# Last batch of a selective scan: B products on TensorE into PSUM, decay from ScalarE into SBUF

**Profiler page.** The page is one execution under the profiler, slowest core; times in us unless marked ns, Lnnn a source line. Parts: engine busy times, 40 slices in busy tenths (PEclk is TensorE's granted clock), DMA queues, the critical chain, the costliest instruction groups (busy, mean ns, idle before and its releaser), DMA issues. The chain is left out here.

```text
span 533.2 us, 7038 instructions
## 1 busy us (share of the span) xinstructions
PE 441.3 (83%) x2192; PEld 322.3 (60%) x2192; DVE 495.0 (93%) x474; ACT 372.6 (70%) x806; POOL 423.3 (79%) x221
## 2 busy tenths in 40 slices
PE   6989998789889999988994868988778645776896
PEld 5858666556656667655653655866657534765664
DVE  3779879999989999899999999999999999999994
ACT  1463756767987856576898966769988756885550
POOL 1025648999966658899977999997889999999992
PEclk9985999999999999999997999999998886868998
DMA  8628502565427990437006710002003512000003
GB/s 275 257 86 323 206 0 100 210 236 167 168 101 297 309 361 31 139 138 252 26 2 247 246 41 0 21 20 80 1 22 98 219 35 85 20 1 0 21 1 98
DMA packets 21332, 65.85 MB, mean 124 GB/s; under 512 B 2768, under 2 KB 3024, under 8 KB 19120
## 3 DMA queue, kind: packets, MB, share of 16 engines
q1 hardware_dynamic: 18192, 56.50, 30.3%
q0 software_dynamic: 2256, 8.13, 4.2%
q10 hardware_dynamic: 848, 0.79, 0.5%
HBM read 53.22 MB, written 12.19 MB: 123 GB/s over the span
## 5 line engine op out<-in xcount | busy, mean ns | idle before, releaser
L519 POOL TENSOR_TENSOR st<-st,cb 128x1024 f32<-128x1024 f32 x127 | 298.0, 2365 | 41.0 <-DVE st L830 31.9
L830 DVE TENSOR_TENSOR_SCAN st<-dA,st 128x1024 f32<-128x1024 f32 x128 | 290.2, 2277 | 4.3 <-ACT dA L620 4.0
L620 ACT ACTIVATE dA<-dl,ch 128x255 f32<-128x255 f32 x512 | 212.6, 465 | 64.5 <-DVE st L830 64.0
L1048 PE MATMUL yp<-cst,st 128*128 128x128 f32 x1024 | 137.6, 288 | 22.6 <-POOL st L519 22.6
L1048 PEld LDWEIGHTS yp<-cst,st 128*128 128x128 f32 x1024 | 123.5, 150 | 36.4 <-POOL st L519 29.5
L819 DVE TENSOR_TENSOR st<-wp,bb 128x1024 f32<-128x1024 f32 x104 | 124.8, 1200 | 2.5 <-DMA bb<-bc_by_state 1.2
L1045 PE MATMUL mp<-wg,xnt 128*128 128x512 f32 x128 | 60.1, 615 | 4.8 <-DVE ur L864 2.3
L1045 PE MATMUL mp<-shared,yd 128*128 128x256 f32 (+1 forms) x224 | 61.7, 429 | 1.1 <-DVE gt L1029 0.8
L1045 PE MATMUL mp<-shared,xgt 128*128 128x512 f32 x120 | 54.5, 597 | 2.8 <-DVE yr L1021 2.3
L510 POOL TENSOR_TENSOR st<-wsb,bb 128x1024 f32<-128x1024 f32 x24 | 56.8, 2367 | 0.0
L1045 PE MATMUL mp<-xnt,wu 128*128 128x256 f32 x224 | 50.5, 380 | 1.6 <-DVE fg L1029 1.6
(11 more groups left out here) (124 smaller groups left out, 400.6 us busy)
## 6 DMA issues: line engine op xcount, KB each, us to landing
shared<-in_exp_w SPq DMA_DIRECT2D x15, 1024.0 KB, 5.2
cb<-bc_by_state SPq DMA_DIRECT2D x16, 512.0 KB, 6.6
bb<-bc_by_state SPq DMA_DIRECT2D x15, 512.0 KB, 4.8
tokens_by_expert<-xr POOLq DMA_DIRECT2D x1, 3840.0 KB, 12.9
xg<-tokens_by_expert SPq DMA_DIRECT2D x15, 256.0 KB, 5.8
ebr<-in_exp_b SPq DMA_DIRECT2D x15, 256.0 KB, 6.0
expert_rows<-yr SPq DMA_DIRECT2D x15, 256.0 KB, 2.0
shared<-in_x SPq DMA_DIRECT2D x8, 256.0 KB, 8.4
```

Source lines behind the costliest of these rows:

```text
L519: nc.gpsimd.tensor_tensor(st[:, q % R_STATE, :], st[:, q % R_STATE, :], cb[:, c * CW:(c + 1) * CW], ALU.mult).then_inc(cm_done, 1)
L620: last = nc.scalar.activation(dA[q % 2][:, n * STEPS + 1:(n + 1) * STEPS], dl[:, i % R_DELTA, 1:STEPS], ACT.Exp, scale=ch[:, j, at:at + 1])
L830: nc.vector.tensor_tensor_scan(st[:, q % R_STATE, :], dA[q % 2][:, :], st[:, q % R_STATE, :], 0.0, ALU.mult, ALU.add).then_inc(scan_done, 1)
L1048: return nc.tensor.matmul(o, src, ident, is_transpose=True, start=start, stop=stop, skip_group_check=True)
```

**Old kernel.**

| | before |
|---|---|
| time, median of 3 | 537.73 us |
| the profiled execution | 534.96 us |
| its span | 533.2 us |
| VectorE (DVE) busy | 495.0 us (93%) |
| TensorE (PE) busy | 441.3 us (83%) |
| GpSimd (POOL) busy | 423.3 us (79%) |
| ScalarE (ACT) busy | 372.6 us (70%) |

**Computes.**

```python
xn = layernorm(x)
u, gate = split(xn @ W_in.T)                 # 1024 channels each
u = silu(causal_conv4(u) + conv_b)
dt, B, C = rmsnorm of the parts of u @ Wx.T  # 32, 16, 16 columns
delta = softplus(dt @ Wdt.T + dt_bias)
# step t, channel d, state n
state = exp(delta * A) * state + (delta * u) * B
y = sum over n of state * C
s = ((y + u * D) * silu(gate)) @ W_out.T
```

**Patch.** In batch 3 the chunks with c = 1 and c = 3 (the second and the fourth of each unit) are "crossed". For these TensorE computes the product of w and B: the stationary operand is w turned by a transpose (task WT, copied out by ScalarE in WA), the moving operand a diagonal matrix for each state and half of the steps, made by ScalarE from the identity and a column of B (BT, BC, BD). The diagonals lie in the parts of `bb` that held the spread B, which is then not loaded. The result lands in `dA[q % 2]` in PSUM, and ScalarE writes the decay of these chunks to SBUF, into the former bias buffer of the experts. The scan reads the decay from SBUF and the product from PSUM and writes `st`. Units 7 and 9 join the units whose second product is GpSimd's, and the step table is changed.

```diff
+CROSSED = {3: (1, 3)}
-POOLED_UNITS = (1, 3, 4, 5, 6, 8, 10, 11, 12, 13, 14, 16, 17, 18, 19, 21, 22, 23, 24, 26, 27, 29, 30, 31)
+POOLED_UNITS = (1, 3, 4, 5, 6, 7, 8, 9, 10, 11, 12, 13, 14, 16, 17, 18, 19, 21, 22, 23, 29, 31)
...
+    "BT": (89,),
+    "BC": (91,),
+    "BD": (95, 97),
+    "WT": (94, 100, 109, 118),
+    "WA": (96, 103, 110, 121),
...
+def crossed(q):
+    return q % CH in CROSSED.get(q // (CH * JT), ())
...
+        bt = sb("bt", [P, TB, STATES])
+        wt = (xgt[:, :, :].rearrange("p (u t) c -> p u t c", u=2), yr[:, :].rearrange("p (u t c) -> p u t c", u=2, t=TB))
+        decay = ebr[:, :, :].rearrange("p s h -> p (s h)")
...
@@ ScalarE, decay of chunk q
+                home = dA[q % 2]
+                if crossed(q):
+                    home = decay
+                    act.wait_ge(decay_cleared, 1)
+                    before = [k for k in range(q) if crossed(k)]
+                    if before:
+                        act.wait_ge(scan_done, before[-1] + 1)
+                elif q >= 2:
                     act.wait_ge(scan_done, q - 1)
...
-                    last = nc.scalar.activation(dA[q % 2][:, n * STEPS + 1:(n + 1) * STEPS], dl[:, i % R_DELTA, 1:STEPS],
+                    last = nc.scalar.activation(home[:, n * STEPS + 1:(n + 1) * STEPS], dl[:, i % R_DELTA, 1:STEPS],
...
+            def diagonals(b, c):
...
+                for tt in range(TB):
+                    for n in range(NC):
+                        at = NC * c + n
+                        made = nc.scalar.activation(diagonal(c)[:, tt, n, :], ident, ACT.Copy, scale=bt[:, tt, at:at + 1])
+                made.then_inc(diag_done, 1)
...
+                    if t[0] == "WA":
...
+                        nc.scalar.activation(wt[t[1] % 2], m.rearrange("p (u t c) -> p u t c", u=2, t=TB),
+                                             ACT.Copy).then_inc(freed["WT"], 1)
...
@@ VectorE
+            def crossed_scan(q):
+                dve.wait_ge(exp_done, q + 1)
+                dve.wait_ge(px_done, on_tensor(q + 1))
+                dve.wait_ge(nsum_done, q - R_STATE + 1)
+                nc.vector.tensor_tensor_scan(st[:, q % R_STATE, :], decay, dA[q % 2][:, :], 0.0,
+                                             ALU.mult, ALU.add).then_inc(scan_done, 1)
+                if q + 2 < CHUNKS and not crossed(q + 2):
+                    dve.wait_ge(scan_done, q + 1)
+                    nc.vector.memset(dA[q % 2][:, :].rearrange("p (n t) -> p n t", n=NC)[:, :, 0:1], 0.0
+                                     ).then_inc(px_cleared, 1)
...
-                    if q + 2 < CHUNKS and not pooled(q + 2):
+                    if q + 2 < CHUNKS and not pooled(q + 2) and not crossed(q + 2):
                         product(q + 2)
...
@@ TensorE
+            def products(q):
+                i, c = divmod(q, CH)
+                pe.wait_ge(diag_done, ordinal(("BD", i // JT, c)) + 1)
+                pe.wait_ge(freed["WT"], i // 2 - BP * min(CROSSED) + 1)
+                pe.wait_ge(scan_done, q - 1)
+                o = dA[q % 2][:, :].rearrange("p (n t) -> p n t", n=NC)
+                for n in range(0, NC, 2):
+                    for tt in range(TB):
+                        last = mm(o[:, n:n + 2, tt * P:(tt + 1) * P], wt[i // 2 % 2][:, i % 2, tt, :],
+                                  diagonal(c)[:, tt, n:n + 2, :], True, True)
+                last.then_inc(px_done, 1)
...
             for q, tasks in PLAN:
+                if q + 1 < CHUNKS and crossed(q + 1):
+                    products(q + 1)
```

More of the change, by code:

```diff
@@ L89 @@
 SUM = 2
-POOLED_UNITS = (1, 3, 4, 5, 6, 8, 10, 11, 12, 13, 14, 16, 17, 18, 19, 21, 22, 23, 24, 26, 27, 29, 30, 31)
-B_LOAD_AT = ((26, 28, 29, 29), (29, 30, 27, 29), (30, 31, 27, 31))
+POOLED_UNITS = (1, 3, 4, 5, 6, 7, 8, 9, 10, 11, 12, 13, 14, 16, 17, 18, 19, 21, 22, 23, 29, 31)
+B_LOAD_AT = ((26, 27, 29, 30), (29, 31, 28, 29), (27, 30, 28, 30))
 AT = {
[3 rows of a table removed]
[3 rows of a table added]
     "SU": (23, 23, 23, 23, 53, 53, 53, 53, 85, 85, 85, 85),
@@ L104 @@
     "XN": (25, 56, 89),
[12 rows of a table removed]
[12 rows of a table added]
     "CH": (3,),
[1 row of a table removed]
[1 row of a table added]
     "RO": (5,),
     "RP": (5,),
[1 row of a table removed]
[1 row of a table added]
     "XT": (11, 13, 16, 17, 23, 25, 27, 29, 32, 38, 41, 43, 46, 50, 53),
[4 rows of a table removed]
[4 rows of a table added]
     "SF": (61, 84, 109),
[10 rows of a table removed]
-}
-FIRST = ("UA", "OA", "G", "LG", "XM", "FG", "BE", "E", "CH", "DP", "DE", "XS", "X", "XR", "B", "OF", "D", "OL",
-         "XP", "OM", "XN", "UC", "XT", "BL", "OQ", "SU", "EV", "GA", "DX", "RO", "U", "RP", "DW", "T", "RT", "LN",
-         "SC", "O", "OP", "BA", "TA", "DM", "Y", "XA", "OR")
[15 rows of a table added]
+}
+FIRST = ("OA", "WA", "G", "LN", "FG", "XM", "E", "DE", "XS", "X", "B", "XR", "BE", "D", "XP", "BT", "UC", "UA",
+         "T", "XT", "OQ", "SU", "OL", "RO", "CH", "EV", "GA", "U", "SC", "O", "OP", "LG", "Y", "RP", "TA", "OF",
+         "WT", "DP", "BA", "DX", "DM", "RT", "XN", "BL", "BC", "DW", "XA", "OM", "OR", "BD")
 LAST = CHUNKS + SUM + 3
@@ L168, in tasks_of @@
         return [(kind,)]
+    if kind in ("BT", "BC"):
+        return [(kind, b) for b in CROSSED]
+    if kind == "BD":
+        return [(kind, b, c) for b in CROSSED for c in CROSSED[b]]
+    if kind in ("WT", "WA"):
+        return [(kind, BP * b + p) for b in CROSSED for p in range(BP)]
     if kind == "OQ":
@@ L204 @@
 ORDER = [t for _, ts in PLAN for t in ts]
-PE_KINDS = ("T", "U", "X", "XM", "D", "G", "RT", "XT", "E", "B", "O", "OP")
+PE_KINDS = ("T", "U", "X", "XM", "D", "G", "RT", "XT", "E", "B", "O", "BT", "WT", "OP")
 JOBS = [t for t in ORDER if t[0] in PE_KINDS]
@@ L217, with on_tensor @@
     BANK[_t], BEFORE_IN_BANK[_t], _had[_b] = _b, _had[_b], _t
+def crossed(q):
+    return q % CH in CROSSED.get(q // (CH * JT), ())
+def on_tensor(chunks):
+    return sum(map(crossed, range(chunks)))
 def pooled(q):
-    return q % CH == POOLED and q // CH in POOLED_UNITS
+    return q % CH == POOLED and not crossed(q) and q // CH in POOLED_UNITS
 def b_loads(b, c):
@@ L230, in on_vector @@
 def on_vector(chunks):
-    return chunks - on_gpsimd(chunks)
+    return chunks - on_gpsimd(chunks) - on_tensor(chunks)
 def on_gpsimd(chunks):
@@ L341, in ssm_moe_program @@
         freed = {n: sem(f"freed_{n}") for n in PE_KINDS[:-1] + ("LG", "BL")}
+        diag_done, px_done, decay_cleared, px_cleared = sem("diag_done"), sem("px_done"), sem("decay_cleared"), sem("px_cleared")
         cleared, zeroed, const_half = sem("cleared"), sem("zeroed"), sem("const_half")
@@ L361, in state, with diagonal @@
             return st[:, q % R_STATE, :].rearrange("p (n t) -> p n t", n=NC)
+        def diagonal(c):
+            return bb[:, c * CW:(c + 1) * CW].rearrange("p (t n s) -> p t n s", t=TB, n=NC)
         def bank(task):
@@ L406, in load_bc @@
                 if which == 0:
-                    if b:
+                    if c in CROSSED.get(b, ()):
+                        return
+                    if b and crossed(last):
+                        sp.wait_ge(px_done, on_tensor(last + 1))
+                    elif b:
                         sp.wait_ge(wb_done, on_vector(last + 1))
@@ L561, in _ @@
                             pool.wait_ge(pb_done, on_gpsimd(2 * CH * p))
+                        if (p - 1) // BP in CROSSED:
+                            pool.wait_ge(filled["WT"], p - BP * min(CROSSED))
                         nc.gpsimd.tensor_tensor(wsb[:, :], pair(dl, p, R_DELTA), pair(ur, p, R_U), ALU.mult).then_inc(w_done, 1)
@@ L615, in exps @@
                     act.wait_ge(delta_done, i // 2 + 1)
-                if q >= 2:
+                home = dA[q % 2]
[6 more added lines that the diff above has]
+                elif q >= 2:
                     act.wait_ge(scan_done, q - 1)
+                    if crossed(q - 2):
+                        act.wait_ge(px_cleared, on_tensor(q - 1))
                 for n in range(NC):
                     at = V_A + NC * c + n
-                    last = nc.scalar.activation(dA[q % 2][:, n * STEPS + 1:(n + 1) * STEPS], dl[:, i % R_DELTA, 1:STEPS],
+                    last = nc.scalar.activation(home[:, n * STEPS + 1:(n + 1) * STEPS], dl[:, i % R_DELTA, 1:STEPS],
                                                 ACT.Exp, scale=ch[:, j, at:at + 1])
@@ L657, in softplus_second_half @@
                 softplus_out(1, spx_done, spe_done, spl_done)
+            def diagonals(b, c):
+                last = CH * JT * b - CH + c
+                act.wait_ge(freed["BT"], list(CROSSED).index(b) + 1)
+                if crossed(last):
+                    act.wait_ge(px_done, on_tensor(last + 1))
+                elif c == POOLED:
+                    act.wait_ge(pb_done, on_gpsimd(last + 1))
+                    act.wait_ge(wb_done, on_vector(last + 1))
+                else:
+                    act.wait_ge(wb_done, on_vector(last + 1))
```

(41 more changed lines are left out.)

**Outcome.** Slower: a run takes 0.54% more time than it did.

The changed kernel takes 539.66 us (median of 20 runs, 537.73 to 543.91) against 536.84 us for the kernel before on the same chips (median of 20). The ratio is 1.0054 with a 95% interval of 1.0037 to 1.0071: slower by 0.5%. Forecast was a gain of 10 us.

What follows compares the result with a forecast made beforehand. The prediction took VectorE to set the pace, with GpSimd also full in the last batch. From 537.7 us it took 14.4 us off VectorE and gave back 4.2 us: 527.5 us, range 522.5 to 533.5.

Steps and rivals of the forecast that it cites:

- Which engine binds, and what leaves it: Last batch: VectorE and GpSimd both full; 14.4 us leaves VectorE, which sets the pace, and 14.2 us leaves GpSimd.
- The price of a product on TensorE, put at 0.9 us: Crossed chunks, last batch: four 256-column matmuls per chunk cost about 0.9 us, by fifteen such in 3.40 us.
- TensorE has room: Crossed chunks: added work lands on engines with room; matmuls have a scan and a product, 3.48 us, before needed.
- The 4.2 us given back for one late chunk, the start of the batch and TensorE's order: Last batch: about 2 us lost at chunk 121, another 2 us to diagonals on ScalarE and TensorE's order.
- The way to slower that the prediction named: Each of 16 crossed chunks over 1 us late through in-order TensorE and ScalarE queues, near 541 us; slower 0.09.
- The step table, taken as free: Whole kernel: the forecast sum, 537.7 - 14.4 + 4.2, has no term for the changed step table.
- the two products handed to GpSimd (units 7 and 9): Earlier units 7 and 9: two products go from VectorE to GpSimd, 2.4 us more off VectorE.

**Why the prediction was wrong.**

**The main cause.** The change slowed the kernel from 536.84 to 539.66 us because what VectorE was spared came back as waiting, most of it for TensorE. From the wait ahead of scan 97 to scan 127 VectorE was spared ten products, about 11.1 us (a step with a product of its own is 3.31 us from scan to scan, one without 2.20). But its idle time there rose from 1.3 to 13.9 us: 7.5 us ahead of six crossed scans (those whose product is TensorE's), each of which starts 0.09 us after that product ends, 1.6 us for another result of TensorE, and 4.6 us for a SiLU on ScalarE that the step table has too late. Behind the last scan VectorE took 12.0 us and not 7.9, as its last gate multiply waits 4.0 us for TensorE, and from 490.75 to 533.39 us the chain that sets the end is TensorE, with no gap over 0.12 us. With only a quarter of each product computed, all else unchanged, the kernel took 533.31 us, 6.4 us less: that is what the other three quarters cost on TensorE in this order of the queues.

The new step table costs 4.1 us by itself (540.92 us without any crossed chunk, ratio 1.0080, 1.0049 to 1.0111). With no crossed chunk it has the same two waits, 4.5 us for the SiLU and 4.9 us at the end, so the two costs overlap and can't be added. With that table the crossed chunks are worth 1.3 us by the medians, which the intervals don't separate from nothing; with the old one and the new tasks put in by hand they cost 11.6 us.

**Which engine binds, and what leaves it: right.** VectorE and GpSimd were both full in the last batch. VectorE's products fell from 104 to 92, 124.8 to 110.3 us on the page, 14.5 us against the forecast 14.4, and the crossed scan takes 2.28 us like any other.

**The price of a product on TensorE, put at 0.9 us: wrong by a factor of two.** It took 1.89 to 1.99 us in 14 of the 16 chunks. The prediction divided 3.40 us by fifteen records and took a record for a matmul; but each product matmul leaves two MATMUL records, so a product of four matmuls has eight. Over 16 chunks that is 32.8 us on TensorE in place of 14.

**"TensorE has room": the step that failed.** The prediction read room from the time allowed: a scan and a product, 3.48 us, from the earliest start of a product to its use. With 1.97 us taken, 1.5 us are left, and the product must still come to the head of TensorE's queue. Sixteen state sums (1.9 us, or 3.4 us at a granted clock of 0.53) or the sixteen records of an output projection (3.6 us) don't fit. Where nothing stood ahead, the product started 0.15 us after the scan it waits for, and its own scan was on time (chunks 103, 113, 115, 119, 125, 127). Where a block stood ahead it started 3.9 us late (105) or 5.0 us late (121, where ScalarE's copy of w, which ended at 501.59 us, would have let it start only 0.27 us sooner). Before the change such blocks waited too, from 420 to 532 us 14.5 us for the gate multiply and 12.1 us for GpSimd, but no scan waited for TensorE.

The Trainium skill's page "TensorE: Matmul & The Clock Gate" (section "Step-by-step: what each phase is for") says that matmuls stay in program order and that only weight loads are pulled ahead of running matmuls. The trace agrees: at chunk 121 the product's weight load starts at 501.67 us, 0.19 us ahead of its first matmul, and there and at chunk 105 the product runs behind the block queued ahead of it.

**The 4.2 us given back for one late chunk, the start of the batch and TensorE's order: right in kind, about a third of the true size.** The waits for results of TensorE came to 12.2 us: 7.5 ahead of crossed scans, 1.6 ahead of an output multiply and 3.1 more than before at the last gate multiply. The wait at chunk 121 was forecast at 2 us and came as 1.36 us ahead of the scan, with 1.56 us for an output multiply behind the same queue. The start of the batch cost 2.0 us (scan 97), as forecast by way of ScalarE: the product started 0.1 us after the copy of w, which stood behind eight diagonals (2.45 us) and a decay. Not foreseen were 2.3 us at 105, 1.0 us at 123, smaller waits at 101 and 111, and the queue at the end. The way to slower that the prediction named (TensorE's and ScalarE's queues in order) is what happened, though at some chunks and not at all sixteen.

**The step table, taken as free: wrong.** VectorE's output multiply at step 108 waits 4.6 us for a SiLU that ScalarE has at 109. That wait is there with or without crossed chunks, and with short products. Moving this entry back to 109 took 1.3 us off by the medians (538.39 us), which the intervals don't separate from nothing; in the traced execution, one of the three slowest of ten, TensorE then waited for the PSUM bank and scan 111 came 3.4 us late. For the two products handed to GpSimd (units 7 and 9) no gain shows in the trace: VectorE's waits from 160 to 260 us rose from 4.2 to 6.7 us, among them 1.4 us for GpSimd's product ahead of scan 37.

**What stays open.** Whether a table exists with which the crossed chunks pay, and how the loss divides between the table and the products where both bring the same wait. Six entries moved in the changed kernel took it to 537.38 us (ratio to before 1.0009, 0.9988 to 1.0031), level with the kernel before, with TensorE still the chain at the end.

**What to carry to other kernels.**

Work moved to an idle engine is free only if it also reaches the head of that engine's queue in time: take its duration and the longest block queued ahead of it, and set their sum against the time from its earliest start to its use. Read the share of busy time last; an engine that idles because nothing needs its results soon can become the bound once something does. A step table tuned as a whole is a change with a price of its own, so time it alone, and count how many records of the profile one call makes before a rate is taken from them.

**What the runs showed of the hardware.**

- Each fp32 matmul of a product leaves two MATMUL records: its four matmuls of 256 columns are the eight records in the timelines above, 1.89 to 1.97 us at full clock. The Trainium skill's page "FP8 and Floating Point Precision" (section "TensorE Precision Notes") gives true fp32 four passes through the array; an estimate from that page, four matmuls of 256 columns, four passes, at 2.4 GHz, is 1.71 us, and the trace is 11 to 15% above it.
- The same eight records took 3.63 us at 467.46 us. From 467.4 to 471.2 us the granted clock was 0.55, close to the 1.2 GHz level, after a stretch of 4.4 us in which TensorE was busy for 1.78 us. Around scan 105 sixteen state sums took 3.40 us at a granted clock of 0.53, and 1.91 us at full clock; TensorE had been idle for 3.84 us. In these places a wait on TensorE also lengthened the work behind it.
- VectorE's last multiply by C, both inputs in SBUF, has two halves. The first started at 523.32 us, while GpSimd's multiply ran from 522.22 to 524.56 us, and took 1.79 us; the second, alone, took 0.68 us. The Trainium skill's page "SBUF — State Buffer" (section "Who interferes with whom") says that a VectorE instruction with two SBUF inputs contends with a GpSimd instruction that reads SBUF, and this trace agrees. In each of the eight kernels traced, the first half takes longer than the second by its overlap with GpSimd's multiply less about 0.13 us (0.16 us longer for an overlap of 0.29 us before the change, 0.41 for 0.54 with the new table alone, 1.11 for 1.24 here), as if VectorE stood still meanwhile. It did not set the time here, as TensorE was busy with output matmuls until 525.79 us. The scans, with one operand in PSUM, stayed at 2.26 to 2.29 us throughout.
